# A gather that adds: the edge embedding moves into the gather's slot ahead of the gathered node row

**Trace summary.** One profiled execution on the slowest core, in us unless ns is written; L12 is line 12 of the kernel. 1 busy time (PEld: TensorE's weight loads), 2 busy tenths in 40 slices (PEclk: granted clock), 3 DMA queues, 4 the chain that ended last, 5 costly groups with the idle time before them and its releaser, 6 DMA issues.

```text
span 1685.4 us, 21260 instructions
## 1 busy us (share of the span) xinstructions
PE 1553.4 (92%) x6952; PEld 1197.1 (71%) x6952; DVE 999.2 (59%) x1720; ACT 455.0 (27%) x715; POOL 421.0 (25%) x566
## 2 busy tenths in 40 slices
PE   8999999999999999999999899578887887999995
PEld 4447888788788787887878688445555555878884
DVE  8976653423334325223354746589999994798554
ACT  1013021212223123113232311034444443232220
POOL 0000100001011010012100212377777772342111
PEclk9999989999999999999999999799999998999997
DMA  2000021212313212125431101266666654110111
GB/s 92 1 2 6 26 87 51 75 50 83 116 50 110 89 50 100 50 109 219 171 119 57 44 19 50 88 205 213 201 209 199 213 163 131 32 32 26 44 38 44
DMA packets 51933, 154.36 MB, mean 92 GB/s; under 512 B 7840, under 2 KB 8096, under 8 KB 49184
## 3 DMA queue, kind: packets, MB, share of 16 engines
q1 hardware_dynamic: 32672, 90.63, 15.7%
q0 software_dynamic: 19200, 62.93, 11.3%
HBM read 122.07 MB, written 31.46 MB: 91 GB/s over the span
## 4 chain that ended last, share of the span: by engine, by line
PE 74%; DVE 9%; issue 5%; DMA 4%; POOL 4%; ACT 2%; DVEq 0%; SPq 0%; POOLq 0%; ACTq 0%
PE banks L1737 14%; PE banks L1739 13%; PE banks L1738 13%; PE banks L1802 11%; PE banks L1594 6%; PE banks L1725 3%; PE banks L1689 3%; PE banks L1835 3%; DVE messages L1410 2%; DMA gathered_more<-x_table,gather_index 2%; POOL gathered_more L684 1%; DVE edge_z L1427 1%; POOL gathered L684 1%; PE banks L1926 1%; DMA gathered<-x_table,gather_index 1%
## 5 line engine op out<-in xcount | busy, mean ns | idle before, releaser
L1737 PE MATMUL banks<-w_first,x_agg_split 128*128 128x512 f32 x400 | 160.5, 401 | 4.5 <-DVE x_agg_split L1352 2.5
L1739 PE MATMUL banks<-w_first,x_agg_split 128*128 128x512 f32 x400 | 156.8, 392 | 0.0
L1738 PE MATMUL banks<-w_first,x_agg_split 128*128 128x512 f32 x400 | 156.5, 391 | 0.0
L632 POOL DMA_DIRECT2D g_spill<-g_out x40 | 21.9, 546 | 492.7 <-DVE r_out L1234 446.6
L1737 PE MATMUL banks<-w_hi,split 128*128 128x512 f32 x320 | 132.5, 414 | 11.0 <-DVE split L1468 5.9
L1737 PE MATMUL banks<-w_second,h_transposed 128*128 128x512 f32 x320 | 125.6, 392 | 6.9 <-DVE h_transposed L1223 6.9
L1739 PE MATMUL banks<-w_hi,split 128*128 128x512 f32 x320 | 128.3, 401 | 0.0
L1738 PE MATMUL banks<-w_lo,split 128*128 128x512 f32 x320 | 128.0, 400 | 0.0
L1739 PE MATMUL banks<-w_second,h_transposed 128*128 128x512 f32 x320 | 125.3, 392 | 0.0
L1738 PE MATMUL banks<-w_second,h_transposed 128*128 128x512 f32 x320 | 125.1, 391 | 0.0
L1876 PE MATMUL banks<-w_edge_split,edge_attr_split 128*128 128x512 f32 x160 | 84.7, 529 | 35.5 <-POOL edge_attr_split L668 35.5
(11 more groups left out here) (231 smaller groups left out, 3429.3 us busy)
## 6 DMA issues: line engine op xcount, KB each, us to landing
w_stage<-in_w_dram SPq DMA_DIRECT2D x8, 2048.0 KB, 7.9
g_spill<-g_out POOLq DMA_DIRECT2D x40, 256.0 KB, 2.3
r_spill<-r_out POOLq DMA_DIRECT2D x40, 256.0 KB, 2.5
g_raw<-g_spill SPq DMA_DIRECT2D x8, 1280.0 KB, 8.3
r_ring<-r_spill SPq DMA_DIRECT2D x40, 256.0 KB, 2.7
edge_attr_raw<-in_edge_attr_dram SPq DMA_DIRECT2D x40, 256.0 KB, 2.6
w_raw<-in_w_dram SPq DMA_DIRECT2D x32, 256.0 KB, 3.6
x_for_residual<-x_spill SPq DMA_DIRECT2D x20, 256.0 KB, 2.5
```

Source lines behind the costliest of these rows:

```text
L1737: nc.tensor.matmul(out, xh[:, c], wh[:, k, :], start=start and k == 0, stop=False)
L1738: nc.tensor.matmul(out, xh[:, c], wl[:, k, :], start=False, stop=False)
L1739: last = nc.tensor.matmul(out, xl[:, c], wh[:, k, :], start=False, stop=stop and k == KT - 1)
```

**Starting point.**

| | us |
|---|---|
| median of three runs (lowest to highest) | 1686.66 (1680.32 to 1686.8) |
| span of the profiled execution | 1685.4 |
| edge stage, first to last gather instruction on GpSimd | 1092.2 to 1391.5 |
| PE busy in the whole span | 1553.4 (92%) |
| DVE / ACT / POOL busy in the whole span | 999.2 / 455.0 / 421.0 |
| PE busy from 1092 to 1400 (308 us) | 250.0 |
| DVE / ACT / POOL busy from 1092 to 1400 | 274.4 / 137.1 / 235.8 |
| mean granted TensorE clock, share of full speed | 0.969 |

**Computes.**

```python
edge_emb = edge_attr @ W_edge + b_edge           # 20000 x 128 @ 128 x 512
msg = jax.nn.relu(node_feats[src] + edge_emb)    # 20000 x 512
aggr = jax.ops.segment_sum(msg, dst, num_segments=N)
h = (1.0 + eps) * node_feats + aggr              # then two MLPs with layer norms
```

**Change tried.** ScalarE copies the embedding from its PSUM bank into the slot, five tiles ahead of its ReLU; the gather waits for that copy and adds the node row to the slot (`compute_op=ALU.add`). ScalarE and VectorE then read the message's input from the slot. The VectorE addition is gone, and so are the unsplit messages: all 160 tiles go through ReLU, remainder and two products. Embeddings run six tiles ahead of their scatter, and the attribute splits one group further ahead. The branch for general edge lists, which these inputs do not take, is adapted.

```diff
-AHEAD = 3
+AHEAD = 6
+COPY_AHEAD = 5
@@ GpSimd
-                    need(g, edge_z_ready, t - 7)
+                    need(g, embedding_copied, t + 1)
                     g.sem_inc(fence, 1)
                     g.indirect_dma_start(gathered(r), None, x3_table[:, :],
                                          bass.IndirectOffsetOnAxis(ap=gather_index[:, at_:at_ + 1], axis=0),
+                                         compute_op=ALU.add).then_inc(rows_gathered[r % 8], 16)
-                    if r % 4 == 0 and not (isinstance(j, int) and j == 0 and r < 4):
-                        attr_lo(4 * j + r // 8, (r // 4) % 2)
+                    if r % 4 == 0 and not (isinstance(j, int) and (j == 0 and r == 0 or t + 4 >= ET)):
+                        ahead = r // 4 + 1
+                        attr_lo(4 * j + ahead // 2, ahead % 2)
@@ ScalarE
+            def embedding_copy(j, r):
+                t = 2 * EPW * j + r
+                need(a, edge_embedded, t + 1)
+                need(a, message_ready, t - 7)
+                nc.scalar.copy(gathered(r), psum_bank[r % 4]).then_inc(embedding_copied, 1)
...
-                    need(a, edge_z_ready, t + 1)
+                    if not (isinstance(j, int) and t + COPY_AHEAD >= ET):
+                        embedding_copy(j, r + COPY_AHEAD)
+                    a.wait_ge(rows_gathered[r % 8], 16 * (4 * j + r // 8 + 1))
                     need(a, message_summed, t - 1)
-                    to = message_whole[:] if whole(r) else messages[:, r % 2, 0]
-                    nc.scalar.activation(to, edge_z[:, r % 2], ACT.Relu).then_inc(message_hi, 1)
+                    nc.scalar.activation(messages[:, r % 2, 0], gathered(r), ACT.Relu).then_inc(message_hi, 1)
@@ VectorE
-                    v.wait_ge(rows_gathered[r % 8], 16 * (4 * j + r // 8 + 1))
-                    need(v, edge_embedded, t + 1)
...
-                    nc.vector.tensor_tensor(edge_z[:, r % 2], psum_bank[r % 4], gathered(r), ALU.add).then_inc(edge_z_ready, 1)
-                    if not (isinstance(j, int) and t == 0) and not whole(r - 1):
-                        message_lo(t - 1, (r + 1) % 2)
+                    message_lo(j, r)
@@ TensorE
-                    if whole(r):
-                        need(pe, message_hi, t + 1)
-                    else:
-                        need(pe, message_ready, splits(j, r))
+                    need(pe, message_ready, t + 1)
...
-                        if whole(r):
-                            last = nc.tensor.matmul(psum_bank[4 + w % 2], onehot_dst_r[:, r % 4, i].bitcast(F32),
-                                                    message_whole[:], start=first, stop=final)
...
-                need(pe, edge_z_ready, t - 3)
+                need(pe, embedding_copied, t - 3)
```

More of the change, by code:

```diff
@@ L68, in closes @@
     return r == EPW * (s + 1) + MARGIN - 1
[L71 to L79, removed]
 def need(eng, sem, value, since=0):
@@ L258, in build @@
         edge_attr_split = at(W_AT + NODE + 4096, "edge_attr_split", [P, 2, 2, D], F32R)
-        edge_z = at(X_AT, "edge_z", [P, 2, D])
+        edge_z_row = at(X_AT, "edge_z_row", [P, D])
         messages = at(X_AT + 4096, "messages", [P, 2, 2, D], F32R)
-        message_whole = at(X_AT + 4096 + 4096, "message_whole", [P, D])
         onehot_dst_r = at(X_AT + 12288, "onehot_dst_r", [P, 4, 2, P], F32R)
@@ L296, in build @@
         B_MLP1 = NT
-        GEN_T, GEN_U, GEN_M = ET, ET - 1, sum(not whole(t) for t in range(ET))
+        GEN_T, GEN_U = ET, ET - 1
         GEN_W = NT
@@ L364, in build @@
         edge_z_ready = sem("edge_z_ready")
+        embedding_copied = sem("embedding_copied")
         message_hi = sem("message_hi")
@@ L670, in _ @@
             attr_lo(0, 0)
+            attr_lo(0, 1)
             g.wait_ge(table_rows_stored[0], 16 * (NT // 2))
@@ L682, in gathers @@
                         need(g, gather_index_ready, 8 * j + r // 4 + 1)
+                    need(g, embedding_copied, t + 1)
                     g.sem_inc(fence, 1)
                     g.indirect_dma_start(gathered(r), None, x3_table[:, :],
-                                         bass.IndirectOffsetOnAxis(ap=gather_index[:, at_:at_ + 1], axis=0)).then_inc(
-                                             rows_gathered[r % 8], 16)
-                    if r % 4 == 0 and not (isinstance(j, int) and j == 0 and r < 4):
-                        attr_lo(4 * j + r // 8, (r // 4) % 2)
+                                         bass.IndirectOffsetOnAxis(ap=gather_index[:, at_:at_ + 1], axis=0),
+                                         compute_op=ALU.add).then_inc(rows_gathered[r % 8], 16)
+                    if r % 4 == 0 and not (isinstance(j, int) and (j == 0 and r == 0 or t + 4 >= ET)):
+                        ahead = r // 4 + 1
+                        attr_lo(4 * j + ahead // 2, ahead % 2)
             window_loop(g, gathers)
@@ L949, in edges_hi @@
                     t = 2 * EPW * j + r
-                    need(a, edge_z_ready, t + 1)
+                    if not (isinstance(j, int) and t + COPY_AHEAD >= ET):
+                        embedding_copy(j, r + COPY_AHEAD)
+                    a.wait_ge(rows_gathered[r % 8], 16 * (4 * j + r // 8 + 1))
                     need(a, message_summed, t - 1)
-                    to = message_whole[:] if whole(r) else messages[:, r % 2, 0]
-                    nc.scalar.activation(to, edge_z[:, r % 2], ACT.Relu).then_inc(message_hi, 1)
-                    if r % 4 == 3 and not (isinstance(j, int) and j == NT // 2 - 1 and r >= 2 * EPW - 5):
-                        ahead = (r + 1) // 4 + 1
+                    nc.scalar.activation(messages[:, r % 2, 0], gathered(r), ACT.Relu).then_inc(message_hi, 1)
+                    if r % 4 == 2 and not (isinstance(j, int) and t + 10 >= ET):
+                        ahead = (r + 10) // 4
                         attr_hi(4 * j + ahead // 2, ahead % 2)
@@ L972, in _ @@
             a.wait_ge(table_rows_ready, NT)
+            for r in range(COPY_AHEAD):
+                embedding_copy(0, r)
+                if r == 3:
+                    attr_hi(1, 0)
             window_loop(a, edges_hi)
@@ L982, in _ @@
                         nc.scalar.copy(edge_attr_split[:, 0, 0, 0:P], edge_attr_raw[:, 0, 0:P]).then_inc(edge_attr_hi, 1)
-                        a.wait_ge(edge_z_ready, GEN_T + d * ET + t + 1)
-                        nc.scalar.activation(messages[:, 0, 0], edge_z[:, 0], ACT.Relu).then_inc(message_hi, 1)
+                        a.wait_ge(edge_z_ready, d * ET + t + 1)
+                        nc.scalar.activation(messages[:, 0, 0], edge_z_row[:], ACT.Relu).then_inc(message_hi, 1)
                     a.wait_ge(edge_window_done, GEN_W + d + 1)
@@ L1406, in w3_lo, with message_lo @@
                                         flat(w3_upper[:, bass.ds(q, 1)]).bitcast(F32), ALU.subtract).then_inc(weights_split, 1)
-            def message_lo(t, b):
+            def message_lo(j, r):
+                t = 2 * EPW * j + r
                 need(v, message_hi, t + 1)
-                nc.vector.scalar_tensor_tensor(messages[:, b, 1], edge_z[:, b], 0.0, messages[:, b, 0].bitcast(F32), ALU.max,
+                nc.vector.scalar_tensor_tensor(messages[:, r % 2, 1], gathered(r), 0.0, messages[:, r % 2, 0].bitcast(F32), ALU.max,
                                                ALU.subtract).then_inc(message_ready, 1)
@@ L1420, in edges_lo @@
                                             None, ALU.is_equal)
-                    v.wait_ge(rows_gathered[r % 8], 16 * (4 * j + r // 8 + 1))
-                    need(v, edge_embedded, t + 1)
-                    if whole(r - 2):
-                        need(v, message_hi, t - 1)
-                    else:
-                        need(v, message_ready, splits(j, r - 2))
-                    nc.vector.tensor_tensor(edge_z[:, r % 2], psum_bank[r % 4], gathered(r), ALU.add).then_inc(edge_z_ready, 1)
-                    if not (isinstance(j, int) and t == 0) and not whole(r - 1):
-                        message_lo(t - 1, (r + 1) % 2)
+                    message_lo(j, r)
                     if r % 4 == 3 and not isinstance(j, int):
@@ L1432, in _ @@
             window_loop(v, edges_lo)
-            message_lo(ET - 1, 1)
             v.wait_ge(edge_window_copied, NT)
@@ L1446, in _ @@
                         v.wait_ge(edge_embedded, GEN_T + d * ET + t + 1)
-                        nc.vector.tensor_tensor(edge_z[:, 0], psum_bank[0], gathered_rows[:, 0], ALU.add).then_inc(edge_z_ready, 1)
+                        nc.vector.tensor_tensor(edge_z_row[:], psum_bank[0], gathered_rows[:, 0], ALU.add).then_inc(edge_z_ready, 1)
                         v.wait_ge(message_hi, GEN_T + d * ET + t + 1)
-                        nc.vector.scalar_tensor_tensor(messages[:, 0, 1], edge_z[:, 0], 0.0, messages[:, 0, 0].bitcast(F32), ALU.max,
+                        nc.vector.scalar_tensor_tensor(messages[:, 0, 1], edge_z_row[:], 0.0, messages[:, 0, 0].bitcast(F32), ALU.max,
```

(8 more changed lines are left out.)

**Forecast.** The prediction took GpSimd to bound the edge stage now, and the DMA engines after the change: doubled gather transfers make 329 us, 29 us more. Taken a little short of that, about 27 us more gives 1713 us, range 1662 to 1755 us.

**Effect.** The kernel now needs 5.6% more time.

The changed kernel takes 1782.4 us (median of 4 runs, 1777.78 to 1784.24) against 1686.24 us for the kernel before (4 runs): a ratio of 1.0563, 95% interval 1.0536 to 1.0591. It is slower by 96 us. The prediction was 1713 us with a range of 1662 to 1755 us: the direction was right, the size was not.

A forecast was written before the change was run, and what follows sets the result against it.

The forecast's parts named there:

- The forecast of 27 us more: Edge stage: gathers' doubled DMA share plus the other queue give 109.7%, 329 us, 29 us more; taken a little short.
- GpSimd paces the stage, not TensorE or VectorE: Edge stage: GpSimd's round of four tiles repeats every 7.72 us; forty rounds are 309 us, the whole stage.
- One more copy fits on ScalarE: Edge stage: ScalarE, busy 137 of 308 us, has room for one copy per tile of about 0.63 us.
- Five tiles of lead for that copy cover the gather's landing: Edge stage: five tiles of lead, about 9.6 us, cover a gather that lands in under 6 us.
- The adding transfer takes the DMA engines twice as long: Gathers' queue: the addition reads slot and table row; if a row takes twice as long, its 45.4% share doubles.
- The stage turns from GpSimd-bound to DMA-bound: Edge stage: with doubled gathers the queues need 109.7% of 300 us, or 329 us, 29 us more than now.
- The extra work on GpSimd: Gathers on GpSimd: extra descriptor work would come on the path one to one; 0.2 us per gather is 32 us.
- The way to the other side: Edge stage: addition costs nothing that shows, gathers run at 0.97 us, 19 us saved, 1668 us; faster by over 0.5%: 0.37.
- The round of 7.25 us: GpSimd's round in the edge stage with all gathers at the median and the slot wait gone; saves about 19 us.

**Why the prediction had the direction and missed the size.**

The main cause is that an indirect DMA that adds occupies GpSimd for 1.57 us instead of 0.97 us at the median, and GpSimd already paced the edge stage. 159 steps of 0.60 us are 96 us, and the kernel lost 96 us. With the same kernel gathering without the addition the time was 1692.25 us, with gathers at 966 ns; with the kernel before gathering with the addition it was 1770.52 us, with gathers at 1562 ns.

The forecast of 27 us more came from another term, the DMA engines, which did not set the time. So the direction came out right partly by luck: the two terms point the same way.

- **GpSimd paces the stage, not TensorE or VectorE: right.** The prediction read this from a round of GpSimd's work that repeated every 7.72 us with only 10.3 us of waiting for the addition's result in the whole stage. Forty such rounds are 309 us, a little too long: the gathers span 299.3 us, 7.53 us a round. The experiments bear the reading out: the new order with plain gathers, which takes 160 additions from VectorE and the fp32 products from TensorE, gained nothing, while time put on GpSimd came out nearly one to one (82 us with the addition in the old order, where 152 gathers of 0.596 us more make 91).
- **One more copy fits on ScalarE: right. Five tiles of lead for that copy cover the gather's landing: not always.** GpSimd waited 15.7 us in all for the copy. The gather's landing went from 3.8 to 5.7 us at the median, and ScalarE's ReLU waited 39 us for gathers, in 45 waits; with plain gathers in the same order it shows no such wait.
- **The adding transfer takes the DMA engines twice as long: right. The stage turns from GpSimd-bound to DMA-bound: wrong.** The engine time of a gather went from 13.8 to 28.1 us, 2.03 times. The forecast took the resulting 329 us as the length of the stage. The engines were busy for some 343 us (0.87 of 393.8), which is the bound that they set; GpSimd was slower than that, so the stage became 394 us long. With rows of half the length the DMA share fell to 0.55, and the kernel still took 1778.6 us.
- **The extra work on GpSimd: this is the step that failed.** The prediction named it, said that it would come on the path one to one, and priced 0.2 us per gather at 32 us as an example; then it left the term out of its sum, with no reason from the rows. It measured 0.60 us per gather, 96 us. With three times the assumed price it was the largest term, and it replaces the DMA term rather than adding to it, since the slower of the two sets the pace.
- **The way to the other side, 19 us of gain if the addition cost nothing: it would not have come.** With the addition taken out the new order took 1692.25 us, a ratio of 1.0031 to before. The 19 us were to come from bringing every gather to its median, as VectorE's load was taken to stretch the others, and from ending GpSimd's wait for the addition to free a slot. (The round of 7.25 us behind them does not follow from the round shown: its four gathers, 4.67 us in all, would be 0.8 us shorter at the median, 6.9 us a round.) Neither happened: VectorE had less to do, yet the mean gather was 1081 ns with plain gathers in the new order and 1079 ns before, and 26.3 us of waits for ScalarE's copy took the place of 10.3 us for the addition. In the trace of the kernel before, the 60 gathers longer than 1.03 us lie beside VectorE's one-hot comparison for 0.33 us on average and the other hundred for 0.11 us, while beside the addition they lie for 0.53 and 0.44 us. The change takes the addition away and keeps the comparison; whether the comparison is what stretches them was not tried.

The Trainium skill, "Collectives: The Full Stack", section "The bandwidth ceiling: the fold count and why AG ≠ RS ≠ AR", says of ReduceScatter, a collective in which the DMA engines add, that it is slower than a copy because the add reads two sources, with two read descriptors for each chunk. The factor of 2.03 in engine time agrees with that. The Trainium skill, "DMA: Bandwidth & Descriptors", section "SWDGE vs HWDGE vs iDMA", says that GpSimd computes the descriptors of such a DMA in software. The instruction that stays at 1.55 us when the bytes are halved fits a cost per descriptor. That the added 0.60 us is descriptor work is an inference from that; the runs show only that it goes with the addition, and neither with the bytes nor with the order of work.

The granted TensorE clock fell from 0.96 (1100 to 1380 us) to 0.85 (1100 to 1480 us) of full speed, a mean of its levels of 1.2 and 2.4 GHz. The trace speaks for this as a result of the loss and not its cause: in the stage TensorE waited for messages 87 us ahead of the first scatter product alone (35 us before), and with plain gathers the clock was 0.93 to 1.00. No run changed the clock alone, so this is argued, not shown.

**What to carry to other kernels.**

Before moving an addition into a DMA, look at the engine that issues it: if GpSimd's instructions already follow each other with next to no waits for data, a longer gather instruction comes on the path once per gather, whatever the other engines save. Here 160 additions less on VectorE gained nothing, as VectorE was not the pacer. So the pacer's own instruction is the term to size first, and an unknown price there belongs in the sum with a range as wide as the instruction itself (here 0.60 us on 0.97). Two resources that one change slows need not add: compute each one's pace and take the slower, as here the 394 us of GpSimd and not the 343 us of the DMA engines.

**What the runs showed of the hardware.**

- An indirect DMA that adds 128 rows to SBUF occupies GpSimd for 1.57 us at the median with rows of 2 KB and for 1.55 us with rows of 1 KB, against 0.97 us without the addition (rows of 2 KB).
- Its last 0.57 us can appear in the record of the next GpSimd instruction: an attribute split went from 1.28 to 1.85 us and an index copy from 0.20 to 0.77 us, though their work was the same. The spacing of the instructions, 10.25 us a round against 7.72, counts that time once.
- It takes the DMA engines twice as long as the plain one (28.1 against 13.8 us of engine time per gather) and 143 packets instead of 80, while the bytes that the profile counts stay the same (0.26 MB each).
- A DMA share of 0.88 over 380 us did not by itself hold the kernel back: at 0.55, with the same instructions on rows of half the length, the time was 1778.6 us against 1782.4.
